# Nucleus step of a four-layer graph kernel: ties dropped inside the gather loop, the adjacency chain projected at its end, finer waits in four projections

**Profiler page.** How to read it: one execution, slowest core, us unless ns; L and a number is a source line. 1 busy time by engine, 2 the same in 40 slices (tenths; PEclk the granted TensorE clock), 3 DMA queues, 4 the chain that set the end, 5 groups by cost and what they waited for, 6 DMA issues and landing times.

```text
span 1271.5 us, 14080 instructions
## 1 busy us (share of the span) xinstructions
PE 957.2 (75%) x4895; PEld 792.3 (62%) x4895; DVE 783.7 (62%) x1286; ACT 487.9 (38%) x875; POOL 109.2 (9%) x122
## 2 busy tenths in 40 slices
PE   4998999676998679985789888987795198100694
PEld 3788788576997668984578777866442044100683
DVE  4653555532665326874489943324799999999543
ACT  4104744351332413236488632233688701000122
POOL 0000000000543003530210000001000000000000
PEclk9999999887999879998989898999998599655798
DMA  8000000000000000001124000001021010000001
GB/s 320 18 0 4 17 1 1 0 1 1 1 0 17 1 1 2 0 0 44 45 71 134 1 1 1 0 18 46 9 78 50 0 46 23 0 0 0 1 1 44
DMA packets 41808, 31.64 MB, mean 25 GB/s; under 512 B 3154, under 2 KB 39708, under 8 KB 41756
## 3 DMA queue, kind: packets, MB, share of 16 engines
q1 hardware_dynamic: 41756, 30.97, 8.0%
HBM read 29.58 MB, written 1.39 MB: 24 GB/s over the span
## 4 chain that ended last, share of the span: by engine, by line
PE 20%; issue 17%; DVE 12%; ACT 5%; DVEq 0%; ACTq 0%; POOL 0%
PE out L775 8%; ACT u_rows_a L587 3%; DVE run L1362 3%; PE scores L806 2%; PE out L891 2%; DVE tmp L1353 2%; PE scores L898 1%; DVE small L1261 1%; PE scores L816 1%; DVE is_tie L1432 1%; DVE kept_tile L1353 1%; PE turned_ps L816 1%; PE scores L694 1%; PE out L703 1%; PE out L694 1%
## 5 line engine op out<-in xcount | busy, mean ns | idle before, releaser
L587 ACT ACTIVATE u_rows_a<-e_rows,small 128x1354 f32<-128x1354 f32 x104 | 146.6, 1411 | 20.3 <-DVE small L1300 20.3
L746 PE MATMUL out<-feat,adj_t 128*128 128x256 f32 (+1 forms) x484 | 109.2, 384 | 1.5 <-DVE x_rows L1081 1.5
L775 PE MATMUL out<-h_rows,kept_strip 128*128 128x256 f32 x484 | 107.9, 379 | 0.0
L746 PEld LDWEIGHTS out<-feat,adj_t 128*128 128x128 f32 x484 | 92.5, 192 | 16.1 <-DVE x_rows L1081 1.9
L775 PEld LDWEIGHTS out<-h_rows,kept_strip 128*128 128x128 f32 x484 | 90.4, 190 | 11.6 <-ACT kept_strip L595 0.2
L907 PE MATMUL scores<-feat_fb,adj_strip 128*128 128x512 f32 x132 | 62.0, 628 | 44.2 <-ACT u_rows_fb L626 40.8
L1306 DVE SCALAR_TENSOR_TENSOR tmp<-e_rows,small 128x1354 f32<-128x1354 f32 x52 | 84.5, 1625 | 0.0
L374 POOL TENSOR_TENSOR strip_lo_buf<-tmp,strip_hi_buf 128x1408 fp32r<-128x1408 f32 x22 | 71.6, 3253 | 120.5 <-ACT strip_hi_buf L474 115.2
L481 ACT ACTIVATE y_rows<-scores,small 128x1354 f32<-128x1354 f32 x22 | 30.7, 1394 | 133.2 <-DVE small L1218 133.2
L816 PE MATMUL scores<-ident,tmp 128*128 128x128 f32 x132 | 18.8, 298 | 80.3 <-issue 74.1
L595 ACT ACTIVATE kept_strip<-scores 128x1408 f32<-128x1408 f32 x12 | 16.2, 1347 | 159.7 <-PE scores L816 159.7
(11 more groups left out here) (335 smaller groups left out, 2298.8 us busy)
## 6 DMA issues: line engine op xcount, KB each, us to landing
adj_strip<-in_adjT SPq DMA_DIRECT2D x22, 704.0 KB, 4.6
adj_t<-in_adjT SPq DMA_DIRECT2D x11, 704.0 KB, 12.7
x_rows<-in_x SPq DMA_DIRECT2D x2, 512.0 KB, 4.0
tmp<-in_L_gnn_W_stack SPq DMA_DIRECT2D x2, 512.0 KB, 4.8
u_weights<-in_L_gnn_U SPq DMA_DIRECT2D x4, 256.0 KB, 3.6
out_rows<-y_rows SPq DMA_DIRECT2D x2, 512.0 KB
tmp<-in_L_gnn_U SPq DMA_DIRECT2D x2, 256.0 KB, 2.9
x_rows<-in_x SPq DMA_DIRECT2D x1, 384.0 KB, 7.6
```

Source lines behind the costliest of these rows:

```text
L587: act.activation(out2[:, (k % 2) * N:(k % 2 + 1) * N], E[:, t, :], [ACT.Relu, ACT.Sign][k % 2], bias=nudged[:, t:t + 1], accum_out=[relu_s ...
L746: ins = pe.matmul(bank[:, 0:n], AT[:, j, cols(t)], features[:, j, 0:n], start=(j == 0), stop=(j == NT - 1))
L775: ins = pe.matmul(OUT[b][:, 0:D], KT[:, b, j, :], H[:, j, :], start=(j == 0), stop=(j == NT - 1))
```

**Starting point.**

| | us |
|---|---|
| three runs | 1272.85, 1270.54, 1269.87 (median 1270.54) |
| profiled execution, device time | 1273.62 |
| its span, first to last instruction | 1271.5 |
| busy: PE / PEld / DVE / ACT / POOL | 957.2 / 792.3 / 783.7 / 487.9 / 109.2 |
| mean granted clock of PE, share of full speed | 0.894 |

**Reference program.**

```python
# L2, two steps
Wh, Ws = split(x @ W)                      # 256 columns each
out = (softmax(Wh @ Ws.T) * adj) @ Wh + x ; leaky_relu
# L3, STEPS = 2
for s in range(STEPS):
    A = nucleus(Xa)                        # logits = Xa W1 W2 W3^T Xa^T; per row keep the
                                           # largest entries up to 0.9 of the softmax mass
    Xf, Xb = Rf @ Xf, Rb @ Xb              # Rf, Rb: adj + I, scaled per row
    Xa = A @ Xa
    Z = Z + (Xf @ U1[s] + Xb @ U2[s] + Xa @ U3[s])
Y = layernorm(X + Z) * gamma + beta
```

**Change tried.**

1. **Ties.** The five small operations stay under their `dve.If(any_tied >= 1)`. The three operations per tile become `drop_ties(t)`, called ahead of `keep_e(t)` in the keep-and-gather loop. The loop stands twice, once under `any_tied >= 1` with the ties, once under `any_tied < 1` without.
2. **Chain.** In A0, ACT only scales the gathered rows into FG; nothing is transposed or projected. In A1, `gather_t` gathers these rows (five tiles ahead of ACT's search), and for each tile PE transposes FG and the newly scaled rows (eight transposes), ACT copies twice, PE projects with all four U (eight products) and adds Y; Y begins as a copy of H made by POOL. U is loaded after L3a. The flag row lies in a PSUM bank of the chain now, and PE waits after each flag until DVE has read it. In A1 the first flag stands behind tile 3 of the chain.
3. **Projections.** Blocks wait only for the earlier tiles that use the same PSUM banks, and stand ahead of the row products; the rows keep their wait for tile t-2.

The buffers change place to match: the kept strip uses ADJ, the scaled rows UR lie behind EQ, UT is twice as wide.

```diff
             sp.wait_ge(strip_hi, STR["L2b"] + NT)
             sp.dma_start(raw[:, :, 128:192], w_rows(w3)).then_inc(ld_w, 16)
-            sp.wait_ge(projected, PJ["L2b"] + NT)
-            for c, u in enumerate([u1[0], u2[0], u1[1], u2[1]]):
-                sp.dma_start(UW[:, :, c * D:(c + 1) * D], w_rows(u)).then_inc(ld_u, 16)
...
             sp.wait_ge(projected, PJ["L3a"] + NT)
+            for c, u in enumerate([u1[0], u2[0], u1[1], u2[1]]):
+                sp.dma_start(UW[:, :, c * D:(c + 1) * D], w_rows(u)).then_inc(ld_u, 16)
             adj_strips(t_gathered)
...
+                    pool.wait_ge(h_rows, 2 * NT)
+                    pool.tensor_copy(Y[:, :, :], H[:, :, :]).then_inc(y_from_h, 1)
                     pool.wait_ge(ld_late, 32)
...
+            def scale_s(t):
                 act.wait_ge(s_gathered, min(t + 2 - t % 2, NT))
+                act.activation(FG[:, t, 0:D], s_half(t), ACT.Copy, scale=rrow[:, t:t + 1])
+                act.activation(FG[:, t, D:2 * D], s_half(t), ACT.Copy, scale=rcol[:, t:t + 1]).then_inc(s_scaled, 1)
+            def scale_t(t):
                 act.wait_ge(t_gathered, t + 1)
                 if t >= 2:
+                    act.wait_ge(t_turned, t - 1)
                 act.activation(UR[:, t % 2, 0:D], t_bank(t)[:, 0:D], ACT.Copy, scale=rrow[:, t:t + 1])
                 act.activation(UR[:, t % 2, D:2 * D], t_bank(t)[:, D:2 * D], ACT.Copy,
+                               scale=rcol[:, t:t + 1]).then_inc(t_scaled, 1)
+            def copy_t(t):
+                act.wait_ge(t_turned, t + 1)
+                if t >= 2:
+                    act.wait_ge(t_product, t - 1)
+                for b in range(2):
+                    ins = act.activation(UT[:, t % 2, 2 * KB * b:2 * KB * (b + 1), :],
+                                         OUT[b][:, :].rearrange("p (k i) -> p k i", k=2 * KB), ACT.Copy)
+                ins.then_inc(t_copied, 1)
+            def out_t(t):
+                act.wait_ge(t_product, t + 1)
+                act.activation(Y[:, t, :], t_z, ACT.Copy).then_inc(t_done, 1)
...
             coarse("A0")
             for t in range(NT):
+                scale_s(t)
...
             coarse("A1")
+            scale_t(0)
             for t in range(NT):
+                if t + 1 < NT:
+                    scale_t(t + 1)
+                copy_t(t)
+                out_t(t)
...
                     wait(pe, turn_hi, p0 + t + 1)
-                    wait(pe, proj_read, p0 + t - 1)
-                    wait(pe, proj_hi, p0 + t - 1)
                     body(t, r).then_inc(projected, 1)
+            def rows_read(p0, t):
+                wait(pe, proj_read, p0 + t - 1)
+                wait(pe, proj_hi, p0 + t - 1)
+            def blocks_read(p0, t, r):
+                back = 3 if r % 2 else 2
+                wait(pe, proj_read, p0 + t - back)
+                wait(pe, proj_hi, p0 + t - back)
...
+            def proj_l2(p0):
+                def body(t, r):
+                    blocks_read(p0, t, r)
+                    turned_blocks(t, r, WH, WL, 4)
+                    rows_read(p0, t)
+                    return rows_times(r, pbank[r % 2][0][:, 0:D], WH, WL, 0, D)
+                return body
...
+            def turn_t(t):
+                pe.wait_ge(t_scaled, t + 1)
+                if t >= 1:
+                    pe.wait_ge(t_copied, t)
+                for b, rows in enumerate([FG[:, t, :], UR[:, t % 2, :]]):
+                    for k in range(2 * KB):
+                        ins = pe.transpose(OUT[b][:, k * P:(k + 1) * P], rows[:, k * P:(k + 1) * P], ident[:, :])
+                ins.then_inc(t_turned, 1)
+            def project_t(t):
+                pe.wait_ge(t_copied, t + 1)
+                if t >= 1:
+                    pe.wait_ge(t_done, t)
+                for c in range(4):
+                    for k in range(KB):
+                        pe.matmul(t_z, UT[:, t % 2, KB * c + k, :], UW[:, k, c * D:(c + 1) * D],
+                                  start=(c == 0 and k == 0), stop=False)
+                pe.matmul(t_z, ident[:, :], Y[:, t, :], start=False, stop=True).then_inc(t_product, 1)
...
                           stop=True).then_inc(flag_sum, 1)
+                pe.wait_ge(flag_read, 2 * (name == "A1") + k + 1)
...
+                    pe.wait_ge(s_scaled, NT)
                     raised(name, 0)
                     raised(name, 1)
                 else:
+                    pe.wait_ge(ld_u, 16 * 4)
+                    for t in range(T_BANKS):
                         gather_t(t)
+                    turn_t(0)
                     for t in range(NT):
+                        if t + T_BANKS < NT:
+                            gather_t(t + T_BANKS)
+                        if t + 1 < NT:
+                            turn_t(t + 1)
+                        project_t(t)
+                        if t == 3:
+                            pe.wait_ge(t_done, t + 1)
                             raised(name, 0)
+                    pe.wait_ge(t_done, NT)
                     raised(name, 1)
...
+                def keep_untied(t, b):
+                    drop_ties(t)
+                    keep_e(t, b)
+                with dve.If(any_tied >= 1):
+                    pipeline(dve, (0, keep_untied), (2, read(GA[name], read_a)), peel=NT)
+                with dve.If(any_tied < 1):
+                    pipeline(dve, (0, keep_e), (2, read(GA[name], read_a)), peel=NT)
```

More of the change, by code:

```diff
@@ L182, in build @@
                 EQ = sb("is_tie", [P, NT, N], mybir.dt.uint8, s5)
-            with ExitStack() as s6:
-                KT = sb("kept_strip", [P, 2, NT, P], F32, s6)
+                UR = sb("u_rows_fb", [P, 2, 2 * D], F32, s5)
             sb("qk_hold", [P, 4 * NP], F32, scope)
@@ L193, in build @@
             bet = sb("beta_bcast", [P, D], F32, scope)
+        tie_row = [L1S[:, b, 0:N] for b in range(2)]
         kept_t = [TMP[:, :], ET2[:, :]]
@@ L606, in s_copy @@
[L606 to L618, removed]
@@ L774, in step @@
                     for j in range(NT):
-                        ins = pe.matmul(OUT[b][:, 0:D], KT[:, b, j, :], H[:, j, :], start=(j == 0), stop=(j == NT - 1))
+                        ins = pe.matmul(OUT[b][:, 0:D], ADJ[:, b, j, :], H[:, j, :], start=(j == 0), stop=(j == NT - 1))
                     ins.then_inc(gathered, 1)
@@ L921, in raised, with proj_l3q @@
                 pe.wait_ge(flag_ready, 2 * (name == "A1") + k + 1)
-                pe.matmul(OUT[1][0:1, c0:c1], onezero[:, 0, 0:1], flags[:, c0:c1], start=True,
+                pe.matmul(flag_out[:, c0:c1], onezero[:, 0, 0:1], flags[:, c0:c1], start=True,
                           stop=True).then_inc(flag_sum, 1)
-            pe.wait_ge(w_lo, WPREP["L3q"])
-            pe.wait_ge(gather_read, GA["L2b"] + NT)
+                pe.wait_ge(flag_read, 2 * (name == "A1") + k + 1)
             def proj_l3a(t, r):
-                ins = rows_times(r, pbank[r % 2][0], WH, WL, 0, 2 * D)
+                blocks_read(PJ["L3a"], t, r)
+                turned_blocks(t, r, VQH, VQL, 2)
+                rows_read(PJ["L3a"], t)
+                return rows_times(r, pbank[r % 2][0], WH, WL, 0, 2 * D)
+            def proj_l3q(t, r):
+                blocks_read(PJ["L3q"], t, r)
                 both = turned_blocks(t, r, VQH, VQL, 2)
-                return ins if both is None else both
-            def proj_l3q(t, r):
-                both = turned_blocks(t, r, VQH, VQL, 2)
-                return both if both is not None else pe.transpose(pbank[r // 2][1][:, 0:P], ident[:, :], ident[:, :])
+                return both if both is not None else pe.transpose(pbank[0][0][:, 0:P], ident[:, :], ident[:, :])
             project_rows(PJ["L3q"], proj_l3q)
@@ L947, in _ @@
                         gather_s(t)
-                    pe.wait_ge(ld_u, 16 * 4)
-                    turn_s(0)
-                    for t in range(NT):
-                        if t + 1 < NT:
-                            turn_s(t + 1)
-                        project_s(t)
-                    pe.wait_ge(s_out, 2 * NT)
+                    pe.wait_ge(s_scaled, NT)
                     raised(name, 0)
```

120 lines of the change are left out of this document (31 added, 89 removed).

**Estimate beforehand.** No engine was always busy, so each stage had its own bound. Projections 23 + 2 + 2, A0 11 and A1 0 made 38 us off the median 1270.54: 1232.5; range 1224 to 1243, or to 1248 with rival (a).

**After the run.** The edit saved 3.0% of the run time.

The changed kernel takes 1232.96 us (median of four runs, 1232.4 to 1233.95) against 1270.2 us of the kernel before beside it: a ratio of 0.970, 95% interval 0.968 to 0.971, 37.2 us faster. In the profiled executions the span falls from 1271.5 to 1231.1 us, 40.4 us.

A forecast was written before the change was run, and what follows sets the result against it.

The forecast's parts named there:

- L2a and L2b, 23 us: Projections of L2: PE's waits ahead of odd tiles' row products go and its clock holds; 23 us won, bounds 0 and 24.2.
- Rival (a): Projections: ACT, or DVE behind it, is late and takes the waits over; some 8 of 23 us remain, 1247; chance 0.2.
- L3q 2, L3a 2: Projections of L3: PE's waits shrink, 2 us each; L3q between 0.7 and 5.1, mostly at its end, L3a 0 to 2.1.
- A0, 11 us: A0: DVE's wait for its first flag goes because PE's queue is short; net 11 us won, 9.5 to 12.5.
- the `If`: A0: DVE passes one more branch; cost taken as 1 us, between nearly nothing and some 2.
- A1, the chain, 29 to 32 us: A1: the chain's added work ahead of the flags makes DVE's answers late; cost 29 to 32 us.
- some 5 was the sign: A1: sign of a right prediction, DVE waiting some 5 us at the second flag, after 25 us at the first.
- A1, the ties, 31 us less 1: A1: dropping ties inside the gather loop overlaps DVE and PE, DVE the bound at 8.9 us a tile; gain 31, less 1.
- The 1 us for the branch at the end: A1: 1 us taken off the ties' gain for the branch over the loop's second copy.
- Rival (b): A1's tie loop: PE never regains its clock and sets the pace, 11.9 us a tile; slower, 1274.5 us; chance 0.05.
- Rival (c): A1: the flags cost less than thought, so the ties' gain shows; at most 29 us more, 1204; chance 0.05.
- (d): A1: the tie block isn't entered any more, PE's 5.95 us a tile sets the pace; 1200 us; chance 0.01.

The follow-up runs named there:

- p_only: The kernel before with only the projections' part of the change (blocks first, finer waits): 1241.11 us, ratio 0.976 to before.
- pt: The kernel before with the projections' and the ties' parts, the chain left as before: 1213.18 us, ratio 0.953 to before.
- t_only: The kernel before with only the ties' part (ties dropped inside the gather loop, which stands twice): 1243.92 us, ratio 0.978 to before.
- c_only: The kernel before with only the chain's part (projected at its end, in A1): 1288.38 us, ratio 1.013 to before.
- twice_only: The kernel before with only its gather loop standing twice, both copies alike, under opposite conditions: one run, 1272.78 us beside 1272.01 of the kernel before.
- after_early: The changed kernel with A1's first flag raised behind tile 2 of the chain instead of tile 3: 1234.32 us, ratio 0.972 to before.

**Why the prediction was right, point by point.**

**The total.** 38 us were summed for a span that lost 40.4, and the median fell by 37.2. The forecast of 1232.5 us met 1232.96, closer than its steps were, and that closeness is luck: the profiled execution of before was itself 3.1 us above the median, and misses of both signs cancel, as follows. The bounds of the steps add up to 1223 and 1247 us, not to the 1224 and 1243 that the prediction gives for them; the stated range hardly changes by it.

**L2a and L2b, 23 us.** Right in mechanism and in size: 25.6, of which up to 5 may be that execution's own. The pair was counted at 4.7 us and takes 4.70; the waits of the earlier trace rows are gone. Rival (a), ACT taking over, is excluded by p_only and by the rows of the pair.

**L3q 2, L3a 2.** 2.3 and 1.3; both within their bounds. In L3q ACT's staging and DVE's split leave PE small stops of 0.3 to 0.4 us, as the step said. But most of the gain is not at the end, where the step had it: 1.5 us come at the first odd tile that waited, the rest as 0.3 to 0.6 us at each later one.

**What was left out:** that PE, coming from a projection without stops, has a higher clock on the whole in the first scores behind it. That is 2.2 us in L2b's attention and 1.3 in A0; p_only and pt have both, t_only and c_only neither. A1's 1.7 us is less certain: pt, with the same projections, takes 177.69 us there, t_only 177.34 without them.

**A0, 11 us.** 10.1. The wait of 12.8 us went, as reasoned from the queue. The term that was mis-sized is the `If`: 1 us was taken between 0 and 2, and the second cast to the first keep grew by 2.2. That is no fixed price of the second copy: in twice_only the same stretch grew by 0.4.

**A1, the chain, 29 to 32 us.** Measured 24.82 + 7.64 = 32.5, just above the upper end; the second answer is 7.9 us late where some 5 was the sign. The tile of 15.06 us is 15.06 in the trace, and the first answer comes 64.6 us after the chain's restart, 64.4 predicted. The tail's gaps do cost PE its clock in two tiles (8.9 us from write to write instead of 7.2), as the step allowed. after_early and c_only show that this loss belongs to the chain and to its end.

**A1, the ties, 31 us less 1.** First scan to last gather was summed to 107.2 us and takes 107.4; scans 8.87 apart, 8.9 predicted. The failing term is again a branch: 0.4 us was added between cast and scan, 2.7 came. So the gain counted from the cast is 28.7 us, not 31. The 1 us for the branch at the end was 0.1. A1 together lost 3.8 us, where 0 was taken: outside the +1 to -2 of that step, inside the +4 to -5 of the sum's bounds.

**Rival (b)**, a PE at the lower clock: PE loses part of its clock in the loop, but DVE's 8.87 us hold, in t_only as in the changed kernel (79.4 and 79.2 us from the second scan to the last). The Trainium skill, "TensorE: Matmul & The Clock Gate", section "HAM oscillation", has it that a loop which waits in every round can lose its clock in each; the granted clock of 0.84 here agrees, but the prediction's 7 us at 0.55 did not come. **Rival (c)** falls with the 25.1 us of the first answer, **(d)** with the eleven scans.

**What to carry to other kernels.**

A change of several parts is worth pricing part by part: here a faster kernel hides a part that costs 17 us, and the view that shows it is the wait for one small answer behind a long stretch of another engine's queue. Where a small answer waits behind bulk work in a queue, put its operation between the pieces of that work; moving the bulk to a place where the answer comes even later only moves the wait. And a wait should name what it protects: a stage that alternates between buffers need not wait for all of the tile two before.

**What the runs showed of the hardware.**

- DVE stops for 1.9 to 2.4 us, without waiting for any engine that the profile shows, behind taken branches, though not behind every one (some 0.3 us in twice_only's A0); where the stop falls moved with the code (1.93 + 1.92 us in twice_only's A1, 4.20 us at one place in the changed kernel, 1.95 us once in the kernel before), and one branch fewer did not change the sum (6.33 and 6.42 us).
- PE's granted clock in a stretch differed with the stretch ahead of it: A0's first score tile ran at 0.63 behind a projection that stops and at 1.00 behind one that doesn't, with the same rest of 1.89 us ahead of it. In L2b only the sum of the first three score tiles is shorter (28.5 to 26.5 us); which of them is slow differs between kernels.
- A PE that rests 1 to 3 us in each tile ran its transposes at up to twice their time (1.4 to 2.4 us instead of 1.20), which cost next to nothing where DVE's tile was longer: in the changed kernel PE set the pace once (scans 9.24 us apart instead of 8.87), and at the end.
